# Row maxima turned and spread for eight heads at a time, the second pass nine steps behind the first

### What does this kernel compute?

```python
x = x + retention(layernorm(x))                    # scores * decay, causal, no softmax
# cross attention:
q, k, v = layernorm(x) @ wq + bq, ctx @ wk + bk, ctx @ wv + bv        # (8, 256, 16 heads, 16)
scores = einsum('bqhd,bkhd->bhqk', q, k) - causal                      # causal = 1e10 above the diagonal
x = x + einsum('bhqk,bkhd->bqhd', softmax(scores / 16), v) @ wo + bo
# experts: softmax gate, argmax, 160 slots for each of 16 experts
x = x + gate * (relu(slots @ w1[e]) @ w2[e])
```

### Which lines change?

The maxima are turned, split and copied after every 6 steps, for 8 heads; the index n counts halves of batches. The second pass starts 9 steps after the first (LAG) instead of 15, and the visits move with it. The ten pieces of the next pair have new steps. The queue sends four copies of rows a batch where it sent two.

```diff
--- before.py
+++ after.py
@@ -169,7 +169,7 @@
         qk = sb("qk", [P, G, PT])
         parts = sb("parts", [P, 2, G, PARTS, PT], BF16)
         mx = sb("mx", [P, 2, 2, H])
-        mrow = sb("mrow", [H, 2, S], BF16)
+        mrow = sb("mrow", [H // 2, 2, 2, S], BF16)
         with ExitStack() as early:
 
 
@@ -307,11 +307,13 @@
                         sp.dma_start(dst, parts[:, which, g, combo[which], :]
                                      ).then_inc(stack_in[p], 16)
 
-            def max_rows(b):
-                sp.wait_ge(m_ok, b + 1)
+            def max_rows(n):
+                b, s = divmod(n, 2)
+                sp.wait_ge(m_ok, n + 1)
                 for r in range(2):
-                    sp.dma_start(qst[KS + r:KS + r + 1, (b // 2) % 2, :, (b % 2) * S:(b % 2 + 1) * S], mrow[:, r, :]
-                                 ).then_inc(max_in[b % 2], 16)
+                    sp.dma_start(qst[KS + r:KS + r + 1, (b // 2) % 2, s * H // 2:(s + 1) * H // 2,
+                                     (b % 2) * S:(b % 2 + 1) * S], mrow[:, s, r, :]
+                                 ).then_inc(max_in[s], 16)
 
             def visit(b, v):
                 if v == 3:
@@ -742,7 +744,7 @@
                 n = 3 * (NU * b + u) + j
                 dve.wait_ge(s_pe, n + 1)
                 if u == 0 and j == 0 and b >= 2:
-                    dve.wait_ge(m_pe, b - 1)
+                    dve.wait_ge(m_pe, 2 * (b - 1))
                 if j == 0:
                     dve.tensor_reduce(mx[:, b % 2, 0, U * u:U * u + U],
                                       SCORE_BANK[n % 3].rearrange("p (h k) -> p h k", h=U), AX, ALU.max).then_inc(s_max, 1)
@@ -751,13 +753,15 @@
                     dve.tensor_reduce(mx[:, b % 2, 1, h:h + 2],
                                       SCORE_BANK[n % 3].rearrange("p (h k) -> p h k", h=2), AX, ALU.max).then_inc(s_max, 1)
 
-            def maxima_rows(b):
-
-                dve.wait_ge(m_pe, b + 1)
+            def maxima_rows(n):
+
+                b, s = divmod(n, 2)
+                half = bank[7][0:H // 2, 0:S]
+                dve.wait_ge(m_pe, n + 1)
                 if b >= 1:
-                    dve.wait_ge(max_in[(b - 1) % 2], 32 * ((b - 1) // 2 + 1))
-                link(dve.tensor_scalar(mrow[:, 0, :], bank[7][0:H, 0:S], -1.0, None, ALU.mult))
-                dve.scalar_tensor_tensor(out=mrow[:, 1, :], in0=bank[7][0:H, 0:S], scalar=-1.0, in1=mrow[:, 0, :],
+                    dve.wait_ge(max_in[s], 32 * b)
+                link(dve.tensor_scalar(mrow[:, s, 0, :], half, -1.0, None, ALU.mult))
+                dve.scalar_tensor_tensor(out=mrow[:, s, 1, :], in0=half, scalar=-1.0, in1=mrow[:, s, 0, :],
                                          op0=ALU.mult, op1=ALU.subtract).then_inc(m_ok, 1)
 
             def visit(b, v):
@@ -1044,16 +1048,18 @@
                                          skip_group_check=True)
                 last.then_inc(s_pe, 1)
 
-            def maxima_turned(b, T):
-                pe.wait_ge(s_max, 3 * NU * (b + 1))
+            def maxima_turned(n, T):
+                b, s = divmod(n, 2)
+                pe.wait_ge(s_max, 3 * NU // 2 * (n + 1))
 
                 pieces_read(*next_piece(T))
-                if b >= 1:
-                    pe.wait_ge(m_ok, b)
+                if n >= 1:
+                    pe.wait_ge(m_ok, n)
                 for q in range(2):
-                    last = pe.transpose(bank[7][0:H, q * P:(q + 1) * P], mx[:, b % 2, q, :], ident)
+                    last = pe.transpose(bank[7][0:H // 2, q * P:(q + 1) * P],
+                                        mx[:, b % 2, q, s * H // 2:(s + 1) * H // 2], ident)
                 last.then_inc(m_pe, 1)
-                turned[0] = b + 1
+                turned[0] = n + 1
 
             def shifted(b, u, j):
 
@@ -1064,8 +1070,8 @@
                 if n == 0:
                     pe.wait_ge(x1_ok, NT)
                     pe.wait_ge(kone_in, 32)
-                if u == 0 and j == 0:
-                    pe.wait_ge(max_in[b % 2], 32 * (b // 2 + 1))
+                if u % (NU // 2) == 0 and j == 0:
+                    pe.wait_ge(max_in[u // (NU // 2)], 32 * (b + 1))
                 for i in range(U if j == 0 else 2):
                     if j == 0:
                         h = U * u + i
@@ -1172,9 +1178,9 @@
                 if scored_at(T) and T >= EARLY:
                     b, k = scored_at(T)
                     scores(b, k // 3, k % 3)
-                if B * BANKS < T < (B + 1) * BANKS + LEAD + PE_VISITS[0]:
-
-                    pe.wait_ge(m_ok, B)
+                if B * BANKS < T < B * BANKS + LAG + PE_VISITS[0]:
+
+                    pe.wait_ge(m_ok, 2 * B)
                     stay_warm(WARM_TAIL)
                 if weighed_at(T):
                     b, k = weighed_at(T)
@@ -1248,8 +1254,8 @@
 
 
 BANKS = 3 * NU
-LAST = BANKS - 1
 LEAD = 3
+LAG = BANKS // 2 + LEAD
 FIRST_PROJECTED = PAIRS - 2
 NORM, APPLY, SECOND = 6, 7, 8
 
@@ -1259,7 +1265,7 @@
 POOL_VISITS = {NORM: 9, 5: 18}
 SP_VISITS = {3: 12}
 
-PIECES = (2, 4, 6, 8, 11, 13, 15, 18, 20, 22)
+PIECES = (0, 2, 4, 6, 7, 9, 11, 13, 15, 19)
 NEXT_ROWS = (12, 13, 14, 15)
 EARLY, STATS_AT = 2, 7
 
@@ -1268,7 +1274,7 @@
 WARM_VISITS = {0: 15, SECOND: 20, 1: 15, 2: 15, 3: 35, 4: 15, 5: 15}
 WARM_TAIL = 5
 WARM_SLOTS = 120
-STEPS = range((B + 1) * BANKS + LEAD + max(POOL_VISITS.values()) + 1)
+STEPS = range(B * BANKS + LAG + max(POOL_VISITS.values()) + 1)
 
 
 def scored_at(T):
@@ -1278,19 +1284,19 @@
 
 def weighed_at(T):
 
-    t = T - BANKS - LEAD
+    t = T - LAG
     return divmod(t, BANKS) if 0 <= t < B * BANKS else None
 
 
 def sums_at(T):
 
-    t = T - BANKS - LEAD
+    t = T - LAG
     return t // 3 - 1 if t % 3 == 2 and 3 <= t < B * BANKS + 3 else None
 
 
 def visits_at(T, visits):
 
-    return [(b, v) for b in range(B) for v, late in visits.items() if T == (b + 2) * BANKS + LEAD + late]
+    return [(b, v) for b in range(B) for v, late in visits.items() if T == (b + 1) * BANKS + LAG + late]
 
 
 def piece_at(T):
@@ -1313,8 +1319,8 @@
 
 def turned_at(T):
 
-    t = T
-    return t // BANKS if t % BANKS == LAST and 0 <= t < B * BANKS else None
+    n, r = divmod(T, BANKS // 2)
+    return n if r == BANKS // 2 - 1 and 0 <= n < 2 * B else None
 
 
 # ---- launch: one core; inputs and outputs as the reference has them ----
```

### What did one profiled run look like?

How to read it: one execution, slowest core, us unless ns; L and a number is a source line. 1 busy time by engine, 2 the same in 40 slices (tenths; PEclk the granted TensorE clock), 3 DMA queues, 4 the chain that set the end, 5 groups by cost and what they waited for, 6 DMA issues and landing times.

```text
span 463.0 us, 8780 instructions
## 1 busy us (share of the span) xinstructions
PE 412.9 (89%) x3463; PEld 348.3 (75%) x3482; DVE 234.8 (51%) x627; ACT 149.0 (32%) x309; POOL 159.9 (35%) x236
## 2 busy tenths in 40 slices
PE   6899989797997989997988887799999999899991
PEld 6798568445754776575666677799998999899990
DVE  4779566786669585979784433112111221112310
ACT  1211521253745365635465421012121221121210
POOL 3636641263447344554543521102211112111121
PEclk9999999989998899999999999899999999999997
DMA  7940164465015500470101106695766787656100
GB/s 239 325 113 1 46 177 102 177 168 155 3 48 159 160 26 27 113 203 29 49 18 33 44 21 205 210 373 189 253 219 219 248 299 245 230 205 220 27 16 10
DMA packets 53112, 64.83 MB, mean 140 GB/s; under 512 B 5212, under 2 KB 47981, under 8 KB 53072
## 3 DMA queue, kind: packets, MB, share of 16 engines
q1 hardware_dynamic: 50080, 60.09, 41.5%
q0 software_dynamic: 2304, 3.85, 2.6%
q10 hardware_dynamic: 688, 0.33, 0.3%
HBM read 42.87 MB, written 9.51 MB: 113 GB/s over the span
## 4 chain that ended last, share of the span: by engine, by line
PE 56%; DVE 19%; DMA 10%; issue 6%; POOL 4%; ACT 3%; SPq 2%; DVEq 0%; POOLq 0%; ACTq 0%
PE bank L1207 11%; PE bank L1231 10%; PE bank L1011 4%; DMA region_q<-slots 4%; DMA out_dram<-region_q 3%; PE bank L1122 3%; PE bank L1097 3%; PE bank L1017 2%; PE bank L933 2%; DVE mx L751 2%; PE bank L943 2%; PE bank L1110 2%; PE bank L1076 2%; DVE x3n L789 2%; PE bank L1042 2%
## 5 line engine op out<-in xcount | busy, mean ns | idle before, releaser
L485 POOL DMA_INDIRECT out_dram<-region_q x32 | 29.1, 910 | 137.4 <-DVE region_q L871 132.5
L439 POOL TENSOR_SCALAR_AFFINE_SELECT pT<-pT 128x256 f32<-128x256 f32 (+1 forms) x96 | 47.8, 511 | 54.2 <-ACT pT L558 53.4
L862 DVE TENSOR_SCALAR region_q<-region_q 80x256 f32<-80x256 f32 x32 | 11.7, 406 | 105.5 <-DMA region_q<-slots 104.1
L558 ACT ACTIVATE pT<-bank 128x512 f32<-128x512 f32 x96 | 55.4, 598 | 24.5 <-PE bank L1076 15.5
L504 ACT ACTIVATE region_q<-bank 128x320 f32<-128x320 f32 (+1 forms) x40 | 18.8, 469 | 104.3 <-PE bank L1231 63.6
L751 DVE TENSOR_REDUCE mx<-bank 128x2 f32<-128x512 f32 x64 | 42.6, 681 | 2.7 <-PE bank L1042 2.6
L1231 PE MATMUL bank<-region_q,region_k 128*128 128x160 f32 x256 | 36.4, 300 | 0.0
L1207 PE MATMUL bank<-region_q,region_k 128*128 128x160 f32 x256 | 36.1, 299 | 0.0
L1207 PEld LDWEIGHTS bank<-region_q,region_k 128*128 128x128 f32 x256 | 35.2, 190 | 0.0
L1231 PEld LDWEIGHTS bank<-region_q,region_k 128*128 128x128 f32 x256 | 35.0, 190 | 0.0
L605 ACT ACTIVATE region_q<-bank 128x480 f32<-128x480 f32 (+1 forms) x32 | 16.1, 504 | 55.9 <-PE bank L1207 55.9
(11 more groups left out here) (156 smaller groups left out, 845.1 us busy)
## 6 DMA issues: line engine op xcount, KB each, us to landing
region_k<-in_L_ffn_w_dram SPq DMA_DIRECT2D x16, 1024.0 KB, 7.5
region_w<-in_L_ffn_w_dram SPq DMA_DIRECT2D x8, 1024.0 KB, 7.7
region_v<-in_L_ffn_w_dram SPq DMA_DIRECT2D x8, 1024.0 KB, 6.6
region_q<-parts SPq DMA_DIRECT2D x48, 128.0 KB, 2.5
region_k<-parts SPq DMA_DIRECT2D x48, 128.0 KB, 2.4
slots<-blank SPq DMA_DIRECT2D x1, 2600.0 KB, 16.1
region_q<-slots SPq DMA_DIRECT2D x16, 162.5 KB, 2.5
xs<-in_x_dram SPq DMA_DIRECT2D x4, 512.0 KB, 5.6
```

The source lines that it names most:

```text
L439: pool.affine_select(out=view, in_=view, compare_op=ALU.is_ge, fill=0.0, base=0, pattern=[[0, heads], [1, P]], channel_multiplier=-1).then ...
L485: pool.indirect_dma_start(out=out_rows, out_offset=bass.IndirectOffsetOnAxis(ap=xd[:, e % 3, j, D + 3:REC].bitcast(U32), axis=0), in_=yo[: ...
L558: act.activation(pT[:, n % 6, :], bank[2 + n % 2], ACT.Exp, scale=1.0 / D ** 0.5).then_inc(exp_ok, 1)
```

### How long did it take before?

| | us |
|---|---|
| median of 3 executions | 467.78 |
| lowest, highest | 466.55, 473.31 |
| profiled execution, its own time | 464.78 |
| its span | 463.0 |
| PE busy in the span | 412.9 (89%) |
| VectorE (DVE) busy | 234.8 (51%) |
| ScalarE (ACT) busy | 149.0 (32%) |
| GpSimd (POOL) busy | 159.9 (35%) |

### What was expected?

The prediction placed the effect in the attention stretch, where TensorE and VectorE run in step. Its terms, -6.0 - 3.4 + 2.0 + 3.2 = -4.2 us, gave 463.6 us; it predicted 463.5 us, range 456 to 469 us.

### Did it help?

Run time went up by 3.7%.

| | before, us | after, us |
|---|---|---|
| median | 467.16 | 486.35 |
| lowest, highest | 466.48, 473.31 | 484.81, 486.78 |
| profiled execution, its own time | 464.78 | 486.49 |
| its span | 463.0 | 484.5 |
| mean granted clock | 0.979 | 0.960 |

The ratio is 1.0374, with a 95% interval of 1.0283 to 1.0465. The forecast was 463.5 us in a range of 456 to 469 us.

A forecast was written before the change was run, and what follows sets the result against it.

The forecast's parts named there:

- The six steps: Attention stretch: six fewer steps of either single kind and six more full ones, 6 x (1.33 + 1.52 - 1.86) = 6.0 us less.
- The wait for the stacked copies: Attention stretch: re-timed pieces end three steps before the next pair's scores, so this 3.4 us wait should go.
- Eight more turns: TensorE in the attention stretch: eight added turns of the maxima at about 0.25 us each, 2.0 us more.
- Eight more pairs on VectorE: Attention stretch: eight added instruction pairs at 0.79 us, 6.3 us, half charged (3.2 us) since VectorE idles in most steps.
- The rival with 479 us: Another 14.4 us of VectorE idling and the full 6.3 us of pairs land on the maxima's path; slower by over 2%: 0.08.

### Why was the prediction wrong?

The main cause is the turning of the maxima in two halves a batch. Alone, with the old distance of 15 steps and the old places of the pieces, it took the kernel from 466.40 to 489.43 us (4.7%). The forecast was 4 us faster, and the changed kernel became 19 us slower. The halves cost in two ways. One is the second meeting of TensorE and VectorE in each batch: a wait put into the old kernel at the middle of each batch, with no other instruction added, took it from 468.01 to 483.84 us (ratio 1.0333, 1.0269 to 1.0398). The other is the added instructions: with the doubled number of transposes, VectorE pairs and row copies but one meeting a batch it took 479.58 us beside the same 468.01 (1.0264, 1.0234 to 1.0294). The two don't add up exactly. The wait cost more by the medians, 15.8 and 11.6 us, but the intervals overlap. The shorter distance and the new places took back about 1% together (1.0374 in place of 1.0475, intervals overlapping).

- **The six steps, forecast at 6.0 us less.** The step that failed here is that each kind of step would keep its own time. The lead-in without shifted banks did shrink from 20.0 to 13.1 us, and the last steps from 22.8 to 18.3 us. But six more full steps cost 6 x 1.86 = 11.2 us, and the single ones now took 1.46 and 2.03 us each in place of 1.33 and 1.52, so the six steps gave 0.2 us even before the full steps grew. The nine last steps also ran at a mean clock of 0.81, against 1.00 before; by an estimate, 0.19 of 18.3 us, that is at most 3.5 us of them. That the visits and VectorE's other work stand closer together there may be a part too, but this is not shown. With the maxima by halves and the old pieces, the distance of nine steps was no faster than fifteen (ratios 1.0549 and 1.0475). The gain forecast for the six steps was not seen.
- **The wait for the stacked copies, 3.4 us less.** It went, as forecast. The pieces end five steps before the next pair's scores, though, not three as the prediction has it; three is by how much the last one was moved forward. Under the same halves and distance the old places had 5.3 us of it, and the ratio was 1.0549 in place of 1.0374.
- **Eight more turns, forecast at 2.0 us.** This step missed by most: the bare wait alone, which the sum left out, cost 15.8 us by the medians. The sum priced a turn as an instruction, 0.25 us, where it is a meeting. TensorE must stand until VectorE has worked off everything ahead of the last maxima; three score banks let it run ahead otherwise. After the change TensorE's turns waited 14.4 us for the maxima, 4.4 us in the worst case, where it had been 0.9 us; 8.5 of the 14.4 us stand before the new turns. The added wait alone held TensorE for 16.7 us in eight meetings, 0.6 to 5.3 us each, in the longest of its four executions. In the changed kernel the 84 full steps took 0.20 us more each, 17 us in all.
- **Eight more pairs on VectorE, forecast at 3.2 us, half of 6.3.** The pair kept its length: 0.41 us for the first instruction at eight partitions as at sixteen. But half a price for VectorE's idle time was too little. With both halves turned together after the twelfth step, turns, pairs and copies of rows cost 11.6 us by the medians, where 2.0 + 3.2 = 5.2 us were charged and the full price is 2.0 + 6.3 = 8.3 us. In its trace the 93 steps from the first score bank grew by 7.6 us, and the last 15 by 4.3 us, where the clock was 0.81 in place of 1.00. What the turns, the pairs and the copies cost singly was not measured.
- **The rival with 479 us** had VectorE idle for another 14.4 us. VectorE's wait for the turns grew by 5.7 us only, to 20.1 us. It was TensorE that waited, the measured time lay 7 us above this rival too, and it was given too little weight (0.08 for slower by over 2%).
- **The clock** stood in no term. Its mean fell from 0.979 to 0.960, after idle time such as the 4.4 us before one turn, behind which work passed at 0.50 of full speed. It isn't most of the loss: an execution of the old kernel with a mean of 0.965 had a span of 466.4 us, one of the changed kernel with 0.966 had 482.8 us, and one with the added wait alone with 0.965 had 479.9 us. By an estimate from the two traces, which takes TensorE as busy in all the time at the lower clock, the clock cost 0.040 of 484.5 us after and 0.021 of 463.0 us before, 19.4 and 9.7 us, so 9.7 us more. How much of the 19 us it really makes was not isolated. The Trainium skill, TensorE: Matmul & The Clock Gate, "HAM oscillation — how this bites in real kernels", describes idle gaps that put the clock down again and again in one kernel; the trace agrees in kind, with a wait for another engine where the page has one for DMA.

Moving the wait didn't help. In the changed kernel with each turn one step later the turns waited 4.6 us in place of 14.4, but rows landed late (4.7 us), pieces waited for the shared bank (4.1 us), and the time was 484.01 us, a ratio of 1.040. So 9.8 us less of this one wait gave no clear gain, as other waits took its place. Whether nine steps pay with turns that need no such wait was not tried.

### What carries over to other kernels?

Before you split a stage that one engine hands to another, count how often the two have to meet in program order, and price a meeting by the other engine's backlog at that step, not by the instruction behind it: eight added meetings here cost between 0.6 and 5.3 us of waiting each. And charge added instructions in full, even on an engine that is idle for half of the span: 5.2 us charged were 11.6 us measured. A test of the meeting costs one line: put the bare wait into the old kernel and time it. The Trainium skill, Trainium Architecture — The Big Picture, "What this means for kernel authors", says that an engine doesn't block another unless a semaphore is put between them; here one more such wait a batch made the whole kernel 3.3% slower, though VectorE was busy for only half of the span.

### What did the runs show of the hardware?

- Halving the partitions of a VectorE instruction on 256 numbers a row left its time as it was: 414 ns at 16 partitions, 411 ns at 8.
- In the old kernel with the new places of the pieces SyncE needed 0.60 to 0.61 us to issue each copy of a piece, and as long for a small copy of a row. Six copies in front of one row copy took 3.9 us (141.78 to 145.66 us), after 3.6 us in which SyncE issued nothing while the rows were ready. TensorE waited for rows twice there, 10.5 us together.
- TensorE's clock fell to 0.50 in the changed kernel not only around 4.4 us of idle time but also around 2.7 us of idle time, at the seventh turn: 0.93 from 163 to 166 us, and 0.50 from 166 to 169 us.
